# Cross-attention of a decoder layer: gate, head copy, residual, statistics and rests in other slots, and a first tile with an early table load and zero matmuls

**Trace summary.** How to read it: one execution, slowest core, us unless ns; L and a number is a source line. 1 busy time by engine, 2 the same in 40 slices (tenths; PEclk the granted TensorE clock), 3 DMA queues, 4 the chain that set the end, 5 groups by cost and what they waited for, 6 DMA issues and landing times. The chain is left out here.

```text
span 473.5 us, 15184 instructions
## 1 busy us (share of the span) xinstructions
PE 411.4 (87%) x6180; PEld 275.0 (58%) x6180; DVE 305.1 (64%) x620; ACT 247.6 (52%) x569; POOL 197.6 (42%) x318
## 2 busy tenths in 40 slices
PE   3778999998999778988988889888888988889797
PEld 1345666666665655666666666666665554444476
DVE  1377998889888764777666676777664222348652
ACT  2135666756554334677667766677665454231300
POOL 6466778666564402235455555544233102210000
PEclk9789999999999996999999999999998999998799
DMA  5700015521200001354444435444320100000022
GB/s 169 251 24 12 26 55 158 177 71 57 89 4 3 9 1 42 116 150 140 144 150 142 125 122 154 143 135 141 114 73 17 31 1 1 0 0 0 1 89 89
DMA packets 45914, 38.19 MB, mean 81 GB/s; under 512 B 5270, under 2 KB 38934, under 8 KB 45846
## 3 DMA queue, kind: packets, MB, share of 16 engines
q1 hardware_dynamic: 45846, 37.23, 25.4%
HBM read 21.41 MB, written 15.73 MB: 78 GB/s over the span
## 5 line engine op out<-in xcount | busy, mean ns | idle before, releaser
L1135 DVE TENSOR_REDUCE b_top<-b_ps_s 128x2 f32<-128x384 f32 (+1 forms) x192 | 109.6, 594 | 57.0 <-PE b_ps_s L820 55.0
L1081 ACT ACTIVATE b_prob<-b_ps_t 128x384 f32<-128x384 f32 (+1 forms) x192 | 101.6, 533 | 72.5 <-PE b_ps_t L820 69.6
L820 PE MATMUL b_ps_t<-stack 51*64 51x128 bf16 (+1 forms) x1024 | 65.0, 235 | 0.0
L820 PE MATMUL b_ps_s<-stack 48*64 48x128 bf16 (+1 forms) x1024 | 64.2, 235 | 0.0
L820 PEld LDWEIGHTS b_ps_t<-stack 51*64 51x64 bf16 x1024 | 50.1, 110 | 0.1
L820 PEld LDWEIGHTS b_ps_s<-stack 48*64 48x64 bf16 x1024 | 48.3, 110 | 0.2
L812 PE MATMUL b_ps_s<-band_in,identb 64*64 64x256 bf16 x256 | 36.0, 294 | 12.6 <-DVE b_top L1135 8.0
L833 PE MATMUL b_ps_o<-b_prob,b_v_bd 128*32 128x192 f32 (+1 forms) x1024 | 43.3, 312 | 0.4 <-ACT b_prob L1081 0.4
L812 PE MATMUL b_ps_t<-band_in,identb 64*64 64x256 bf16 x256 | 37.4, 298 | 1.0 <-ACT b_prob L1081 1.0
L199 POOL TENSOR_TENSOR qk_cos<-qk,consts 128x512 f32<-128x512 f32 x16 | 24.1, 1509 | 27.8 <-DVE qk L416 27.8
L281 PE MATMUL b_ps_a<-consts,zT 128*128 128x512 f32 x64 | 34.1, 659 | 1.3 <-ACT qkT L350 0.8
(11 more groups left out here) (195 smaller groups left out, 949.8 us busy)
## 6 DMA issues: line engine op xcount, KB each, us to landing
stack<-qk_terms SPq DMA_DIRECT2D x128, 96.0 KB, 2.3
qk_terms<-split SPq DMA_DIRECT2D x32, 192.0 KB, 2.6
qk_terms<-split SPq DMA_DIRECT2D x32, 128.0 KB, 2.0
consts<-in_consts SPq DMA_DIRECT2D x4, 630.5 KB, 5.1
xres<-in_x SPq DMA_DIRECT2D x16, 128.0 KB, 2.2
qk_terms<-split SPq DMA_DIRECT2D x32, 64.0 KB, 1.8
enc<-in_ctx SPq DMA_DIRECT2D x16, 128.0 KB, 2.2
out<-x_out SPq DMA_DIRECT2D x8, 256.0 KB, 2.1
```

The lines of the kernel that those rows point to most:

```text
L820: m = pe.matmul(ps[64 * x:64 * x + 64, col:col + w], left[r, s, at, 64 * kb:64 * kb + 64], right[r, s, at, tok:tok + w], start=False, stop ...
L1081: nc.scalar.activation(prob[:, n, START[b]:START[b] + COLS[b]], ps_t[u % 2][:, 0:COLS[b]], ACT.Exp, scale=float(D2) ** -0.5).then_inc(exp_ ...
L1135: nc.vector.tensor_reduce(dst, src, AX.X, ALU.max).then_inc(max_done, 1)
```

**Old kernel.**

| | before |
|---|---|
| median of 3 runs | 469.63 us |
| the profiled execution: time / span | 475.35 us / 473.5 us |
| mean granted TensorE clock | 0.96 |
| busy: PE / DVE / ACT / POOL | 87% / 64% / 52% / 42% |
| PE busy, 0 to 40 us (clock 0.87) | 24.55 us |
| PE busy, 270 to 300 us (clock 1.00) | 26.81 us |
| DVE, ACT, POOL busy, 270 to 300 us | 21.19, 21.70, 15.19 us |

**Reference program.**

```python
# x, ctx: (32, 64, 256)
x = x + attn(layernorm(x))               # 16 heads of 16, rope, softmax over 64, out_w, out_b
x = x + xattn(layernorm(x), ctx)         # per batch, the 256 channels are the tokens:
#   q, k, v = split(x^T @ w_in^T + b_in)       8 heads of 8
#   scores masked to |q - k| <= 64, softmax, o = attn @ v
#   y = relu((o @ w_out^T + b_out)^T) * ctx;   out = w_ct^T y + b_ct
x = x + moe(layernorm(x))                # 12 experts, F = 32, top 2 of softmax(x @ gate_w^T),
#   capacity limit; h = silu(x w1^T * x w3^T) @ w2^T
```

**Change tried.**

- Gate matmuls (PE) go from slot 7 to slot 11, ahead of the output projection, and the copy of the logits (ACT) from slot 8 to the end of slot 11.
- The copy of the transposed heads `onT` (ACT) goes from slot 10 to slot 9.
- The rests (DVE) go from slot 0 to slot 1.
- Residual add, statistics and aggregation of the third norm (DVE) go from slots 4, 5, 6 to 5, 8, 9 (in steps without scores of a later tile they stay at 4, 5, 6).
- The statistics of the second norm are taken one step ahead, in slots 9 and 10, for tile `t + 1`; those of tile 5 in step 13 of self-attention.
- In the first tile ScalarE runs a one-element exponential at the start, TensorE runs four matmuls of zeros before the first constants are there, and the bias of the self-attention output is turned in another bank after the values, with its add at the end of VectorE's step; GpSimd adds it to tile 0 one step later.

```diff
+        pe.wait_ge(cleared, 3)
+        zeros = v_bd[:].rearrange("p s b h g d -> p (s b h g d)")
+        for k in range(FILL):                                  # FILL = 4
+            pe.matmul(ps_o[:, 0:D], zeros[:, 0:P], zeros[:, 0:D], start=True, stop=True).then_inc(filled, 1)
...
+        nc.scalar.activation(table[:], v_bd[0:1, 0, 0, 0, 0, 0:1], ACT.Exp).then_inc(table_loaded, 1)
...
-                if t == 1:
+                if t == 2:
                     pool.wait_ge(bias_done, 1)
-                pool.tensor_tensor(xres[:, i, :], xres[:, i, :], out_bias[:], ALU.add).then_inc(xb_done, 1)
+                    pool.tensor_tensor(xres[:, 0, :], xres[:, 0, :], out_bias[:], ALU.add).then_inc(xb_done, 1)
+                if t > 1:
+                    pool.tensor_tensor(xres[:, i, :], xres[:, i, :], out_bias[:], ALU.add).then_inc(xb_done, 1)
...
-                if t == 1:
-                    for ch in range(2):
-                        m = pe.matmul(ps_v[:, 0:D], c["vb"][:, ch, :], c["wo"][:, ch, :], start=(ch == 0), stop=(ch == 1))
-                    m.then_inc(bias_turned, 1)
-                    pe.wait_ge(bias_done, 1)
...
                 m.then_inc(v_done, 1)
+                if t == 1:
+                    for ch in range(2):
+                        m = pe.matmul(ps_o[:, 0:D], c["vb"][:, ch, :], c["wo"][:, ch, :], start=(ch == 0), stop=(ch == 1))
+                    m.then_inc(bias_turned, 1)
...
-            if t == 1:      # vector, ahead of the qk bias
-                dve.wait_ge(loaded[2], 16)
-                dve.wait_ge(bias_turned, 1)
-                nc.vector.tensor_tensor(out_bias[:], ps_v[:, 0:D], c["ob"][:], ALU.add).then_inc(bias_done, 1)
...
+            if t == 1:      # vector, after qk_rope
+                dve.wait_ge(loaded[2], 16)
+                dve.wait_ge(bias_turned, 1)
+                nc.vector.tensor_tensor(out_bias[:], ps_o[:, 0:D], c["ob"][:], ALU.add).then_inc(bias_done, 1)
...
+MEASURED = 13
...
-            if u == 7 and live(t, 8):
+            if u == 11 and live(t, 8):      # tensor, ahead of the projection to y
                 i = t - 8
                 pe.wait_ge(zT3_copied, i + 1)
                 want(pe, logits_copied, i)
-                want(pe, oT_copied, min(2 * (t - 5), 2 * TILES))
+                want(pe, oT_copied, min(2 * (t - 5) + 1, 2 * TILES))
                 for ch in range(2):
                     m = pe.matmul(ps_o[:, D:D + E], zT[:, ch, i, :], c["gate"][:, ch, :], start=(ch == 0), stop=(ch == 1))
                 m.then_inc(logits_done, 1)
...
-                if u == 8 and live(t, 8):
-                    act.wait_ge(logits_done, t - 8 + 1)
-                    nc.scalar.copy(logits[:, t - 8, :], ps_o[:, D:D + E]).then_inc(logits_copied, 1)
...
-                if u == 10 and live(t, 6):
+                if u == 9 and live(t, 6):
                     i = t - 6
                     act.wait_ge(onT_done, i + 1)
                     want(act, y_done, i)
                     nc.scalar.copy(onT[:], ps_c[:, 0:D]).then_inc(onT_copied, 1)
                 if u == 11 and live(t, 0):
                     first_part(t, s0, ps_a)
+                if u == 11 and live(t, 8):
+                    act.wait_ge(logits_done, t - 8 + 1)
+                    nc.scalar.copy(logits[:, t - 8, :], ps_o[:, D:D + E]).then_inc(logits_copied, 1)
...
+        def norm3_slots(t):
+            return (5, 8, 9) if queries(t) else (4, 5, 6)
...
-            if u == 0 and live(t, 1) and t - 1 >= AHEAD_STEPS:
+            if u == 1 and live(t, 1) and t - 1 >= AHEAD_STEPS:
                 rests(t - 1, (s0 - 1) % SLOTS, ps_a)
-            if u == 3 and live(t, 0):
-                nc.vector.bn_stats(stats[:, s0, :], xres[:, t, :]).then_inc(stats_done, 1)
-            if u == 4 and live(t, 0):
-                nc.vector.bn_aggr(mv[:, s0, :], stats[:, s0, :]).then_inc(mv_done, 1)
-            if u == 4 and live(t, 7):
+            if u == norm3_slots(t)[0] and live(t, 7):       # residual add, x2_done
...
-            if u == 5 and live(t, 7):
+            if u == norm3_slots(t)[1] and live(t, 7):       # bn_stats of the third norm
...
-            if u == 6 and live(t, 7):
+            if u == norm3_slots(t)[2] and live(t, 7):       # bn_aggr of the third norm
...
+            if u == 9 and live(t + 1, 0):
+                nc.vector.bn_stats(stats[:, (s0 + 1) % SLOTS, :], xres[:, t + 1, :]).then_inc(stats_done, 1)
+            if u == 10 and live(t + 1, 0):
+                nc.vector.bn_aggr(mv[:, (s0 + 1) % SLOTS, :], stats[:, (s0 + 1) % SLOTS, :]).then_inc(mv_done, 1)
```

More of the change, by code:

```diff
@@ L81, in self_attention @@
     minus_mean = sb("minus_mean", [P, SLOTS, 1])
+    table = sb("table", [1, 1])
     out_bias = sb("out_bias", [P, D])
@@ L103, in self_attention @@
     minus_mean_done = sem("a_minus_mean")
+    table_loaded = sem("a_table_loaded")
+    filled = sem("a_filled")
     bias_turned = sem("a_bias_turned")
@@ L217, in body @@
                 want(pe, pT_copied, 2 * i)
+                if t == 4:
+                    pe.wait_ge(bias_done, 1)
                 for hh in range(HC):
@@ L385, in body @@
                 nc.vector.bn_aggr(mv[:, s0, :], stats[:, s0, :]).then_inc(mv_done, 1)
-            if t in NORMED:
-                dve.wait_ge(x1_done, NORMED.index(t) + 1)
+            if t in NORMED + (MEASURED,):
+                dve.wait_ge(x1_done, (NORMED + (MEASURED,)).index(t) + 1)
             ahead("vector", dve, t, "stats")
@@ L442, in body @@
                 nc.vector.tensor_tensor(qk_rope[:, :], qk_cos[:, :], qk_rot[:, :], ALU.add).then_inc(rope_done, 1)
+            if t == 1:
+                dve.wait_ge(loaded[2], 16)
+                dve.wait_ge(bias_turned, 1)
+                nc.vector.tensor_tensor(out_bias[:], ps_o[:, 0:D], c["ob"][:], ALU.add).then_inc(bias_done, 1)
             ahead("vector", dve, t, "late maxima")
         run_steps(dve, body, LAGS)
+FILL = 4
 AHEAD_STEPS = 5
@@ L940, in between @@
                 m.then_inc(oq_done, 1)
-            if u == 7 and live(t, 8):
-                i = t - 8
-                pe.wait_ge(zT3_copied, i + 1)
-                want(pe, logits_copied, i)
-                want(pe, oT_copied, min(2 * (t - 5), 2 * TILES))
-                for ch in range(2):
-                    m = pe.matmul(ps_o[:, D:D + E], zT[:, ch, i, :], c["gate"][:, ch, :], start=(ch == 0), stop=(ch == 1))
-                m.then_inc(logits_done, 1)
             if u == 7 and live(t, 5):
@@ L964, in between @@
                 project(t, ps_a)
+            if u == 11 and live(t, 8):
+                i = t - 8
+                pe.wait_ge(zT3_copied, i + 1)
+                want(pe, logits_copied, i)
+                want(pe, oT_copied, min(2 * (t - 5) + 1, 2 * TILES))
+                for ch in range(2):
+                    m = pe.matmul(ps_o[:, D:D + E], zT[:, ch, i, :], c["gate"][:, ch, :], start=(ch == 0), stop=(ch == 1))
+                m.then_inc(logits_done, 1)
             if u == 11 and live(t, 6):
@@ L1143, in early @@
         def early(t, what):
-            for i, first in enumerate(NORMED):
+            for i, first in enumerate(NORMED + (MEASURED,)):
                 s = i % SLOTS
@@ L1155, in early @@
                     nc.vector.bn_aggr(mv[:, s, :], stats[:, s, :]).then_inc(mv_done, 1)
-                if t == first + 1 and what == "rest":
+                if i < AHEAD_STEPS and t == first + 1 and what == "rest":
                     rests(i, s, ps_b)
@@ L1167, in queries @@
             return live(t, EARLIER) and t - EARLIER >= EARLY_SCORES
+        def norm3_slots(t):
+            return (5, 8, 9) if queries(t) else (4, 5, 6)
         def before_max(t, s0, u):
-            if u == 4 and live(t, 0):
[L1172 to L1175, removed]
-            if u == 5 and live(t, 7):
+            if u == 10 and live(t + 1, 0):
+                dve.wait_ge(stats_done, t + 2)
+                want(dve, norm_done, t - 1)
+            if u == norm3_slots(t)[1] and live(t, 7):
                 dve.wait_ge(x2_done, t - 7 + 1)
@@ L1189, in between @@
             by_head = ps_c[:].rearrange("p (h d) -> p h d", d=16)
-            if u == 0 and live(t, 1) and t - 1 >= AHEAD_STEPS:
+            if u == 1 and live(t, 1) and t - 1 >= AHEAD_STEPS:
                 rests(t - 1, (s0 - 1) % SLOTS, ps_a)
-            if u == 3 and live(t, 0):
-                nc.vector.bn_stats(stats[:, s0, :], xres[:, t, :]).then_inc(stats_done, 1)
-            if u == 4 and live(t, 0):
-                nc.vector.bn_aggr(mv[:, s0, :], stats[:, s0, :]).then_inc(mv_done, 1)
-            if u == 4 and live(t, 7):
+            if u == norm3_slots(t)[0] and live(t, 7):
                 i = t - 7
@@ L1201, in between @@
                                                op0=ALU.add, op1=ALU.add).then_inc(x2_done, 1)
-            if u == 5 and live(t, 7):
+            if u == norm3_slots(t)[1] and live(t, 7):
                 i, s = t - 7, (s0 - 7) % SLOTS
```

(6 more changed lines are left out.)

**After the run.** Change in run time: -3.6%.

The changed kernel takes 453.27 us (median of 4 runs, 452.42 to 454.43) against 470.47 us for the kernel before on the same comparison (4 runs, 468.8 to 472.06). The ratio is 0.9636, 95% interval 0.9591 to 0.9682: 17.2 us less, 3.6% faster. The profiled execution has a span of 452.0 us; the one of before, with 473.5 us, was slower than that kernel's median, so the two traces differ by 21.5 us where the medians differ by 17.2.

A forecast was written before the change was run, and what follows sets the result against it. TensorE was taken to bound the steady cross-attention steps, busy 26.81 of 30 us. Terms 6.6 + 5.5 - 2.5 + 3.3 - 0.5 = 12.4 us gave 457.2 us; the forecast was 458 us, range 451 to 465 us.

The forecast's parts named there:

- The head copy is worth 0.55 us a step, 6.6 us: Steady cross-attention steps: copy one slot earlier and gate ahead of the projection remove most of TensorE's wait, 6.6 us gained.
- VectorE's moves take away two thirds of the wait for the maxima, 5.5 us: Steady cross-attention steps: two operations ahead of slot 5's maximum move away, saving 5.5 of 8.2 us waited.
- Minus 2.5 us, because work pushed to late slots delays GpSimd: Steady steps: statistics in slots 8 to 10 delay maximum 11, top parts and third norm 0.2 us a step.
- The strongest case named for a slower kernel: Cross-attention: late third norm holds GpSimd, delaying TensorE's slot 3 over 1 us in 16 steps; about 473 us; slower 0.03.
- The first tile gives 3.3 us: 1.3 for the table load and 2.0 for the bias: Start of self-attention: table load of 1.28 us and bias add holding VectorE, 2.0 us, leave the chain; together 3.3 us.
- The zero matmuls: nothing counted: First tile: they may raise the first projection's clock, but may end after z is ready; nothing counted.
- The sixth tile's statistics cost 0.5 us in self-attention: Self-attention: taking the sixth tile's statistics there costs about 0.5 us.

**Why the prediction was right, and where its terms were off.**

The forecast was 458 us, in a range of 451 to 465; measured were 453.27 us. It was right in the direction, the range and the main cause, and too low in the gain: 12.4 us counted (from 469.63 us), 17.2 us measured (from 470.47).

**The main cause** is that TensorE, which is busy almost all the time in cross-attention, no longer stands in front of the output projection waiting for ScalarE's copy of the heads. With the copy one slot earlier and the gate ahead of the projection, and nothing else changed, the kernel took 460.72 us, ratio 0.9752 (0.9686 to 0.9818), and this wait fell from 14.2 us in 16 steps to 1.5 us. The stretch between the first and the last output projection shrank from 206.6 to 196.3 us, and the time in it in which TensorE is not busy from 22.6 to 13.8 us; with the whole change they were 193.5 and 10.3 us. The second cause is the first tile, about 5.7 us, and the third VectorE's moves, about 5.5 us.

Point by point:

- *The head copy is worth 0.55 us a step, 6.6 us.* The mechanism was right, the size too small. (A step is 13.2 us there, from one head copy at 269.84 us to the next at 283.04, and not 13.5; nothing in the sum rests on it.) The trace's waits had been counted between 170 and 360 us, 12 steps with 9.6 us; the steps after that have 4 more with 4.7 us. And the gate was taken as a part of the same gain, while it seems to give its own: with the copy alone moved the steady steps took 199.6 us and the kernel 0.9879 of the time before (0.9825 to 0.9933), with copy and gate 196.3 us and 0.9752 (0.9686 to 0.9818). The gate's 0.61 us fill the time in which TensorE would still stand in front of the projection. Together 10.3 us instead of 6.6, in traces that differ by 2 us or more from one to the next.
- *VectorE's moves take away two thirds of the wait for the maxima, 5.5 us.* Right: alone they cut that wait from 8.2 to 2.6 us and the steady steps by 5.5 us (kernel 467.28 us, ratio 0.9893, 0.983 to 0.9956).
- *Minus 2.5 us, because work pushed to late slots delays GpSimd.* Near in size, as far as single traces tell, but not where it was looked for. VectorE's moves alone, which are that work, gave nothing back that can be seen: the wait for the maxima in the steady steps fell by 5.9 us (7.1 to 1.2), the steps by 5.5. The loss shows when both parts are in. Alone, copy and gate cut TensorE's idle time in the steady steps by 8.8 us (22.6 to 13.8) and VectorE's moves by 6.0 (to 16.6), which adds to 14.8; the changed kernel cut it by 12.3, and the two others with the same slots (without the zero matmuls, and with the bias turned as before) by 10.8 and 13.9. So about 2.5 us are given back, with 1.5 us to either side. In the trace this is seen as a new wait of TensorE for the DMA of the stacked tops, 3.3 us in 5 places (4.4 and 2.0 us in the two others); it was 1.7 us with copy and gate alone, so half of it comes without VectorE's moves, and none is seen with these moves alone. GpSimd makes the tops after the third norm, for which it now stands idle for 3.77 us in a step until VectorE's late aggregation; in that step the tops begin 0.4 us behind the last maximum (272.79 against 272.38). That the norm is the cause was argued from the rows, not tested by a run of its own. The strongest case named for a slower kernel was this same chain; it exists, at about a fifth of its forecast strength (3.3 us, not 16).
- *The first tile gives 3.3 us: 1.3 for the table load and 2.0 for the bias.* This term was off by 2.4 us. With the first tile's part alone the kernel took 463.52 us, ratio 0.9823 (0.975 to 0.9896). Where the traces compare best, at the last wide projection of self-attention, the four kernels with the old start are there at 150.5 to 152.2 us (mean 151.4) and the two with the whole new start at 145.3 and 146.1: 5.7 us earlier. The table load brought what was forecast (z starts at 5.11 instead of 6.48 us), and so did the bias's own wait (the add of the query and key bias stood 2.0 us behind its projection before, and 0.1 us after). But with the bias alone turned back in the changed kernel this point came 3.4 us later, and the kernel took 456.43 us instead of 453.27. What was left out is TensorE's clock in the second step. In the kernel before it is busy 1.60 of 4.50 us ahead of the second projection, which then runs at a granted clock of 0.50 (1.2 GHz) and takes 3.75 us; in the changed kernel it is busy 2.87 of 4.90 us there, and the projection takes 1.96 us at 1.00. In eight traces the bias's place alone sorts these times: 3.12 to 3.75 us with the bias first, 1.95 or 1.96 us with the bias later.
- *The zero matmuls: nothing counted.* Right for the time, for another reason than given (that they might end too late). They made the first projection short in two of three traces (1.95 and 1.96 us, but 3.75 in the third); without them it took 3.42 us. The changed kernel without them took 454.53 us, ratio 0.9626 beside 0.9636: no difference. The third projection, 3.37 us with them and 1.98 us without, took the gain back in the pair of traces at hand; that the zero matmuls cause this is not shown, as with the same zero matmuls and the old slots it took 2.17 us.
- *The sixth tile's statistics cost 0.5 us in self-attention.* They cost nothing there: with VectorE's moves alone, which contain these statistics, self-attention's sixteen subtractions of the maximum ran from 31.7 to 169.2 us, and from 31.7 to 169.1 in the kernel before.

The sum, by the means of the traces: the two kernels with the old slots took 205.8 us from the first to the last output projection, the three with the new slots 194.3 us, 11.5 us less; with 5.7 us from the start this is 17.2 us, as measured. That it meets to the tenth is luck, since the three kernels with the new slots differ by 4.3 us among themselves. Counted had been 9.6 us (6.6 + 5.5 - 2.5) and 2.8 us (3.3 - 0.5).

Open: the ratios of the three parts multiply to 0.948 (0.9823 x 0.9752 x 0.9893), less than the 0.9636 of the whole. The kernel before had a median of 472.7 us in the comparison of the parts and of 470.47 us in that of the whole. Against 470.47 us the parts gain 7.0, 9.8 and 3.2 us, together 19.9, where the whole gains 17.2; that difference is as large as what the slots give back, but it crosses two comparisons and does not measure it.

The Trainium skill bears on two of these points. By the Trainium skill, "ScalarE: Activation LUTs", section "What ACT_TABLE_LOAD costs", a load takes about 1283 ns and a switch to another set, with its drain, about 2.66 us. The trace agrees on the load (1.28 us) and shows no drain on this path, which is a first load and not a switch: z started right at the end of the load before and came only 1.37 us earlier after the change. By the Trainium skill, "TensorE: Matmul & The Clock Gate", section "What's actually happening", the number of matmuls that run at the low clock at a kernel's start varies from run to run. The traces agree, with 1.96, 1.95 and 3.75 us for the first projection behind the same zero matmuls.

**What to carry to other kernels.**

Where one engine bounds a pipelined step, list its waits over all steps, not over a window (14.2 us in 16 steps here, where the window had shown 9.6), and see whether the producer of each can go one slot ahead; then try independent work of the bound engine, here the gate, directly in front of the consumer, which took the kernel from 0.9879 to 0.9752 of the time before. Waits for different engines added up nearly in full here (8.8 and 6.0 us of TensorE's idle time alone, 12.3 us together). In a start-up phase, price a detour on the chain with what its idle time does to TensorE's clock in the next step: turning the bias back put 1.6 us of wait on the chain, and the end of self-attention came 3.4 us later. And before two single traces are compared, look at how far traces of the same program part by their clock: here by 4.5 us at one landmark.

**What had not been expected of the hardware.**

- A projection of four 512-column matmuls takes anything from 1.95 to 3.75 us in the first 25 us of these kernels, and the difference is larger than the table load that the change moves (1.28 us). In the second step it went with the bias's place; in the first, behind the same zero matmuls, it was 1.95, 1.96 and 3.75 us.
- The same program spreads by its granted clock: the kernel before took 469.25 us in a run at 0.978 and 475.32 us in one at 0.964, more than VectorE's moves are worth. Between 180 and 190 us, where its trace has TensorE busy for 8.82 of 10 us, the clock was 0.53, and 1.00 in three of the other traces.
- For the very first projection the profile's granted clock reads 1.00 in the stretch in which the four matmuls took 3.75 us (kernel before, 8.4 to 12.2 us) as well as in that where they took 1.96 us (changed kernel, 6.9 to 9.0 us). At the start the duration of the matmul tells the level, not the column.

```profile
8.40:12.20 3.80, 3.76 (x5) 1.73 (x6) 0.00 (x0) 0.60 (x1) 1.69 (x4) 1.00 0.20 46
```

```profile
6.90:9.00 2.10, 2.06 (x8) 0.85 (x10) 0.66 (x3) 0.00 (x0) 1.82 (x6) 1.00 0.42 176
```
